# The edge list sorted inside the first diffusion group, edge values by indirect DMA, and GpSimd's sums placed after both splits

### What does this kernel compute?

```python
def diffusion(x, adj, alpha, w, d, fc_w, fc_b):
    h = einsum('bnd,ed->bne', x, fc_w) + fc_b
    a = sigmoid(alpha)[:, None]
    w_eff = w * clip(d, 0, 1) @ w.T
    for _ in range(8):
        ax = einsum('nm,bmd->bnd', adj, h)
        h = h + (1 / 8) * (a * 0.5 * (ax - h) + h @ w_eff - h + x)
    return h

def edge_attention(H, W_lin, W_val, a, W_out, A0, src, dst):       # A0 is adj
    Xq, Xv = heads(H @ W_lin.T), heads(H @ W_val.T)
    e = einsum('behd,hd->beh', leaky_relu(Xq[:, src] + Xq[:, dst], 0.2), a)
    e = e + log(A0[src, dst] + 1e-8)[None, :, None]
    attn = softmax of e over the edges that share a source
    Y = segment_sum(attn[..., None] * Xv[:, dst], src)
    return Y @ W_out.T

x = layernorm(x + diffusion(...))
x = layernorm(x + gcn_and_lstms(...))
x = layernorm(x + edge_attention(...))
x = layernorm(x + masked_self_attention(...))
```

### What was edited?

The diffusion setup loads the edge list too; GpSimd's first column sums wait for both of VectorE's splits, and the splits of x come behind the sums. VectorE's binomials are spread between the splits of the square.

```diff
 # setup, SyncE: src_i, ends_i, iota and place_col are loaded behind x, on order.loaded
 # setup, GpSimd
-            for b in range(GB):
+            def split(b):
                 pool.wait_ge(first_in[b], 16)
                 pool.tensor_copy(x_s[:, 0, b], x[:, b]).then_inc(first_hi, 1)
...
             pool.wait_ge(act_hi, 1)
-            pool.wait_ge(dve_lo, 1)
+            pool.wait_ge(dve_lo, 2)
             column_sums(0, at_s, 0)
+            split(0)
+            split(1)
             pool.wait_ge(act_hi, 2 + C)
             pool.wait_ge(dve_lo, 2 + C)
             column_sums(1, a2t_s, 2 * C - 1)
+            split(2)
+            split(3)
 # setup, VectorE
+            binomial(0)
             for c in range(C):
                 dve.wait_ge(act_hi, 2 + c + 1)
                 dve.tensor_tensor(a2t_s[:, 1, c], ps_a[:, c], f(a2t_s[:, 0, c]), ALU.subtract).then_inc(dve_lo, 1)
+                for s in (2 * c + 1, 2 * c + 2):
+                    if s < STEPS:
+                        binomial(s)
```

```diff
 # diffusion, SyncE, behind the loop
+            sp.wait_ge(edge_step, 7)
+            for i in range(2):
+                sp.dma_start(edges.rows[i].rearrange("(c p) -> p c", p=P), edges.col[:, :, i],
+                             allow_slow_non_contiguous=True).then_inc(edges.stored, 16)
 # diffusion, GpSimd, between the loop and the last group's splits
+            pool.wait_ge(edge_step, 8)
+            for c in range(EC):
+                pool.indirect_dma_start(out=edges.value[:, c:c + 1], out_offset=None,
+                                        in_=d["adj"].rearrange("n (m a) -> (n m) a", a=1),
+                                        in_offset=bass.IndirectOffsetOnAxis(ap=edges.place[:, c:c + 1], axis=0)
+                                        ).then_inc(edges.picked, 16)
 # diffusion, VectorE
+            def rank_edges():
+                less, src_row = scratch[:, 0], scratch[:, 1, 0]
+                dve.tensor_copy(src_row, order.src_i[:])
+                dve.tensor_copy(order.ends[:], order.ends_i[:]).then_inc(edge_step, 1)
...
+                for c in range(EC):
+                    last = dve.tensor_scalar(less[:, c], order.key_row[:], order.key_col[:, c:c + 1], None, ALU.is_lt)
...
+                dve.tensor_reduce(order.rank[:], less, AX.X, ALU.add).then_inc(edge_step, 1)
+                dve.wait_ge(edge_step, 4)
+                for c in range(EC):
+                    last = dve.tensor_scalar(scratch[:, 1, c], order.iota[:], order.rank[:, c:c + 1], None, ALU.is_equal)
+                last.then_inc(edge_step, 1)
+            def sorted_ends():
+                dve.wait_ge(edge_cols, 1)
+                dve.tensor_copy(edges.col[:], ps_out[:, 1, 0:2 * EC].rearrange("p (c i) -> p c i", c=EC)
+                                ).then_inc(edge_step, 1)
...
+                dve.tensor_copy(edges.place[:], order.flat[:]).then_inc(edge_step, 1)
+            def body(g, first):
+                if first:
+                    rank_edges()
+                base(g, 0)
...
+                    if first and b == 1:
+                        sorted_ends()
...
+            body(0, True)
+            with dve.Fori(1, NG) as g:
+                body(g, False)
 # diffusion, TensorE, behind the third base of group 0
+            def sort_edges():
+                pe.wait_ge(edge_step, 5)
+                perm = norm.sum[:, 1].rearrange("p c d -> p (c d)").rearrange("p (r e) -> p r e", r=EC)
+                for r in range(EC):
+                    for c in range(EC):
+                        last = pe.matmul(ps_out[:, 1, 2 * r:2 * r + 2], perm[:, c, r * P:(r + 1) * P],
+                                         order.ends[:, c], start=c == 0, stop=c == EC - 1)
+                last.then_inc(edge_cols, 1)
```

```diff
 # edge attention, the gathers' block, SyncE
+                sp.wait_ge(edges.stored, 2 * 16)
+                for i in range(2):
+                    sp.dma_start(row[:, i], edges.rows[i].rearrange("(a e) -> a e", a=1).to_broadcast([P, EDGES])
+                                 ).then_inc(rows_in, 16)
+                sp.dma_start(node[:], d["node"]).then_inc(rows_in, 16)
 # then iota, w twice, head_mask, a_col, w_out and ident on small_in, and the mask's load
 # edge attention, VectorE
-                attention_constants(dve, keep, loaded, t_step)
-                dve.wait_ge(adj_rows, 1)
-                dve.tensor_tensor(picked[:], ps[:, Q:Q + 2], dst_hot_t[:], ALU.mult).then_inc(step, 1)
-                dve.wait_ge(step, 1)
-                dve.tensor_reduce(a0[:], picked[:], AX.X, ALU.add).then_inc(step, 1)
...
+                dve.wait_ge(rows_in, 3 * 16)
+                for c in range(C):
+                    last = dve.tensor_scalar(gather[:, c, 1], row[:, 1], node[:, c:c + 1], None, ALU.is_equal)
+                last.then_inc(hot, 1)
+                dve.wait_ge(hot, 1)
+                for c in range(C):
+                    last = dve.scalar_tensor_tensor(gather[:, c, 0], row[:, 0], node[:, c:c + 1],
+                                                    f(gather[:, c, 1]), ALU.is_equal, ALU.add)
+                last.then_inc(hot, 1)
+                dve.wait_ge(small_in, 7 * 16)
+                dve.tensor_scalar(a_blocks[:], head_mask[:], a_col[:], None, ALU.mult)
+                dve.tensor_copy(w_s[:, 0], w[:]).then_inc(weights, 1)
+                dve.wait_ge(weights, 1)
+                dve.tensor_tensor(w_s[:, 1], w[:], f(w_s[:, 0]), ALU.subtract).then_inc(weights, 1)
+                def constants(t):
+                    if t == 0:
+                        dve.wait_ge(edges.picked, 16 * EC)
+                        dve.tensor_scalar(a0[:], edges.value[:], 1e-8, None, ALU.add).then_inc(step, 1)
...
+                    elif t == 2:
+                        attention_mask(dve, keep, loaded, t_step)
+                    else:
+                        attention_eps(dve, keep, t_step)
...
-                staggered(dve, ((0, z_low), (1, leaky), (2, logits)))
+                staggered(dve, ((0, z_low), (1, leaky), (2, logits)), constants)
 # edge attention, TensorE: the picking products go; in group 0 each gather waits for hot, each image for weights
```

More of the change, by code:

```diff
@@ L72, in wait_apart, with staggered @@
         eng.sem_inc(c.aside, 1)
-def staggered(eng, stages):
+def staggered(eng, stages, between=None):
     def slots(g, ts, first, final):
@@ L83, in slots @@
                     do(g, t - lag)
-    slots(0, range(GB), True, False)
+    for t in range(GB):
+        slots(0, range(t, t + 1), True, False)
+        if between:
+            between(t)
     with eng.Fori(1, NG) as g:
@@ L158, in start_pool, with __init__, diffusion_setup @@
         pool.memset(self.power[:], -0.5)
-def diffusion_setup(nc, d, keep):
+class Edges:
+    def __init__(self, nc, ctx):
+        sb = lambda n, s, t=F32: ctx.enter_context(nc.sbuf_tensor("e_" + n, s, t))
+        self.col = sb("col", [P, EC, 2])
+        self.place = sb("place", [P, EC], I32)
+        self.value = sb("value", [P, EC])
+        self.rows = nc.dram_tensor("edge_rows", (2, EDGES), F32).ap()
+        self.picked, self.stored = (ctx.enter_context(nc.semaphore("e_" + n)) for n in ("picked", "stored"))
+class EdgeOrder:
+    def __init__(self, nc, ctx):
+        sb = lambda n, s, t=F32: ctx.enter_context(nc.sbuf_tensor("e_" + n, s, t))
+        self.iota = sb("iota_edges", [P, EDGES])
+        self.place_col = sb("place_col", [P, C])
+        self.ends_i = sb("ends_i", [P, EC, 2], I32)
+        self.ends = sb("ends", [P, EC, 2])
+        self.src_i = sb("src_i", [P, EDGES], I32)
+        self.key_row = sb("key_row", [P, EDGES])
+        self.key_col = sb("key_col", [P, EC])
+        self.rank = sb("rank", [P, EC])
+        self.flat = sb("flat", [P, EC])
+        self.loaded = ctx.enter_context(nc.semaphore("e_loaded"))
+def diffusion_setup(nc, d, keep, order):
     at_s, a2t_s, ct_s, c2t_s, g_s, v_sum, x_s, x = keep
@@ L216, in _ @@
                 sp.dma_start(x[:, b], rows(d["x"][b])).then_inc(first_in[b] if b < GB else x_in, 16)
+            sp.dma_start(order.src_i[:],
+                         d["src"].rearrange("(a e) -> a e", a=1).to_broadcast([P, EDGES])).then_inc(order.loaded, 16)
+            sp.dma_start(order.ends_i[:], d["edge_ends"]).then_inc(order.loaded, 16)
+            sp.dma_start(order.iota[:], d["iota"][:, 0:EDGES]).then_inc(order.loaded, 16)
+            sp.dma_start(order.place_col[:], d["node"]).then_inc(order.loaded, 16)
             sp.wait_ge(x_in, 16 * (BATCH - GB))
+            sp.wait_ge(order.loaded, 4 * 16)
         @block.gpsimd
         def _(pool):
-            for b in range(GB):
+            def split(b):
                 pool.wait_ge(first_in[b], 16)
@@ L312, in _, with binomial @@
             dve.wait_ge(dve_w, 6)
-            for s in range(STEPS):
+            def binomial(s):
                 for k in range(STEPS - s):
@@ L430, in _, with diffusion @@
                         last.then_inc(pe_w, 1)
```

(193 more changed lines are left out.)

### What did one profiled run look like?

One profiled execution on the slowest core, in us unless ns is written; L12 is line 12 of the kernel. 1 busy time (PEld: TensorE's weight loads), 2 busy tenths in 40 slices (PEclk: granted clock), 3 DMA queues, 4 the chain that ended last, 5 costly groups with the idle time before them and its releaser, 6 DMA issues. The chain is left out here.

```text
span 1394.5 us, 22320 instructions
## 1 busy us (share of the span) xinstructions
PE 1209.6 (87%) x6848; PEld 930.9 (67%) x6848; DVE 872.8 (63%) x2322; ACT 678.6 (49%) x1494; POOL 335.5 (24%) x380
## 2 busy tenths in 40 slices
PE   3999999999688898899799788097968999999996
PEld 2689898979576797689589588086534555555552
DVE  7813434343345777877767767744547778888886
ACT  2212020202024553554555455134559998998994
POOL 5324242421211311411401201421530011111112
PEclk9999999999969999999999889599879999999998
DMA  7000000000110000000000000200000000000001
GB/s 194 1 31 24 8 23 8 23 8 0 36 53 1 1 1 1 0 0 0 0 0 0 0 1 1 86 1 0 0 0 1 1 16 9 15 15 8 16 16 31
DMA packets 25511, 21.93 MB, mean 16 GB/s; under 512 B 2406, under 2 KB 20332, under 8 KB 25324
## 3 DMA queue, kind: packets, MB, share of 16 engines
q1 hardware_dynamic: 25452, 21.20, 5.2%
HBM read 17.00 MB, written 4.19 MB: 15 GB/s over the span
## 5 line engine op out<-in xcount | busy, mean ns | idle before, releaser
L1725 DVE CUSTOM_DVE_ANT_0 t_prob<-t_banks,t_mask 128x512 f32<-128x512 f32 x256 | 165.9, 686 | 61.9 <-PE t_banks L1790 61.9
L1798 PEld LDWEIGHTS t_banks<-ident,t_prob 128*128 128x128 f32 x1024 | 111.6, 141 | 122.7 <-issue 48.4
L1686 ACT ACTIVATE t_prob<-t_prob,t_low 128x512 f32<-128x512 f32 x256 | 185.9, 729 | 0.5 <-DVE t_low L1725 0.5
L932 ACT ACTIVATE d_gates<-d_banks,d_gate_bias 128x264 f32<-128x264 f32 (+2 forms) x312 | 161.4, 571 | 49.5 <-PE d_banks L100 39.1
L1798 PE MATMUL t_banks<-ident,t_prob 128*128 128x128 f32 x1024 | 151.0, 280 | 6.1 <-DVE t_prob_turned L1734 4.1
L1694 ACT COPY t_prob_turned<-t_banks 128x512 f32<-128x512 f32 x192 | 111.6, 582 | 10.7 <-PE t_banks L1798 10.4
L519 ACT CAST base_split<-ps_base 128x512 fp32r<-128x512 f32 x32 | 18.8, 587 | 154.6 <-PE ps_base L100 154.6
L938 ACT ACTIVATE d_gates<-d_state 128x512 f32<-128x512 f32 (+2 forms) x88 | 45.7, 519 | 72.8 <-DVE d_state L1037 42.9
L98 PE MATMUL d_banks<-d_h_dozens,d_wih_split 128*128 128x264 f32 (+1 forms) x208 | 66.0, 317 | 15.9 <-DVE d_h_dozens L1009 9.9
L1790 PE MATMUL t_banks<-t_qk 32*128 32x512 f32 x512 | 73.9, 647 | 2.7 <-DVE t_low L1725 2.7
L149 DVE TENSOR_SCALAR x_all<-ln_sum,ln_mean_var,ln_rstd 128x128 f32 (+1 forms) x192 | 55.3, 352 | 32.5 <-POOL ln_rstd L141 32.1
(11 more groups left out here) (341 smaller groups left out, 3202.0 us busy)
## 6 DMA issues: line engine op xcount, KB each, us to landing
x_all<-in_x SPq DMA_DIRECT2D x16, 256.0 KB, 5.6
xt<-in_xT SPq DMA_DIRECT2D x16, 256.0 KB, 2.6
out<-x_all SPq DMA_DIRECT2D x16, 256.0 KB, 2.3
s_adjt<-in_adjT SPq DMA_DIRECT2D x1, 1024.0 KB, 6.0
s_adj<-in_adj SPq DMA_DIRECT2D x1, 1024.0 KB, 8.3
d_at<-in_adjT SPq DMA_DIRECT2D x1, 1024.0 KB, 5.5
d_wih<-in_WihT SPq DMA_DIRECT2D x1, 1024.0 KB, 5.1
e_adj<-in_adj SPq DMA_DIRECT2D x1, 1024.0 KB, 5.9
```

What stands on the lines that cost most here:

```text
L932: act.activation(gates[:, k % 2, GATE[gate], 0:columns(k)], ps[:, n % RING, 0:columns(k)], ACT.Tanh, bias=gate_b[:, p - 1, GATE[gate]:GATE ...
L1686: act.activation(prob[:, r % RING, h], prob[:, r % RING, h], ACT.Exp, bias=low[:, r % RING, h:h + 1], scale=-1.0, accum_out=sums[:, r // C ...
L1725: dve.tensor_tensor_reduce(prob[:, r % RING, h], ps[:, S + h], mask[:, r % C], 1.0, -BIG, ALU.add, ALU.min, low[:, r % RING, h:h + 1]).the ...
L1798: last = pe.transpose(ps[:, T + h % 2, k * P:(k + 1) * P], prob[:, r % RING, h, k * P:(k + 1) * P], ident[:])
```

### How long did it take before?

| what | before |
|---|---|
| time, median of 3 runs | 1396.18 us |
| the profiled execution's own time | 1396.35 us |
| its span in the trace | 1394.5 us |
| TensorE busy | 1209.6 us (87%) |
| VectorE busy | 872.8 us (63%) |
| ScalarE busy | 678.6 us (49%) |
| GpSimd busy | 335.5 us (24%) |

### What did the forecast say?

The prediction took the kernel to be bound by waits where the change acts, not by an engine's work. It summed 21 + 2 - 1 - 1 = 21 us, from 1396.2 to 1375 us, with a range of 1367 to 1382 us.

### Faster or slower?

Faster: a run takes 1.1% less time than it did.

The changed kernel takes 1376.87 us (median of 4 runs, 1376.32 to 1379.00) against 1395.05 us in the runs beside them: a ratio of 0.9887, with a 95% interval of 0.9849 to 0.9925, or 1.1% faster.

What follows compares the result with a forecast made beforehand.

Steps and rivals of the forecast that it cites:

- edge part, 20 us: Start of the edge attention: 21 us saved against the second z subtraction at 918.31, less 1 us for constants.
- setup part, 2 us: Diffusion setup: starting GpSimd's sums after VectorE's second split should give about 2 us.
- The ranking and the picking leave the stretch.: Between the dilated layer's last write and second z subtraction, 35.6 us: ranking, permutation products and adjacency products go.
- The loads, 6.2 us behind the last write.: Start of the edge stage: the loads stay, kept at 888.9 although fewer are waited for; last write at 882.71.
- The one-hot operations, 3.6 us.: VectorE after the loads: eight operations at 0.35 us at most, 1 us for a cold first one, to 892.5.
- Two gathers and a split, 5.0 us.: After the one-hot operations: two batches of gathers, each under 2.9 us, and one split, to about 897.5.
- 1 us back for constants between VectorE's slots.: Edge stage: scatter and mask constants fall between VectorE's first slots; 1 us given back for those that don't fit.
- 1 us for the unrolled group and the permutation; the ranking hidden.: Diffusion start: ranking hidden in VectorE's waits of up to 6.4 us; permutation products and unrolled group cost 1 us.
- GpSimd's two indirect transfers have slack.: The transfers that fetch the edge values were claimed to have slack; no cost was given in the sum.
- The way to the other side that the forecast feared: Last diffusion group: indirect transfers delay splits and norms, unrolled group stalls on code, over 24 us together; slower: chance 0.02.
- GpSimd's first sum collides with VectorE's second split: Diffusion setup: the first sum takes 4.3 us against 1.4 us for later ones, so it probably collides with that split.

### Why was the prediction right?

The forecast was 1375 us, 21 us less than before; the time is 1376.87 us, 18.2 us less than the 1395.05 us beside it: right in direction and nearly in size. The main cause is the shorter start of the edge attention. The stretch from the dilated layer's last write to VectorE's second z subtraction fell from 35.6 to 17.1 us, 18.5 of the 19.7 us by which the two profiled spans differ. With the edge part alone, the setup put back, the stretch was 17.6 us and the kernel 13.7 us faster (9.3 to 18.0 by its interval; 12.0 between the medians); with the setup part alone the ratio was 0.9991 (0.9970 to 1.0013).

That the sum came so near is partly luck. Its edge part, 20 us, was 1.5 us too large; its setup part, 2 us, was 1.1 us too small and rested on a wrong step; and the 2.2 us that the outputs of the diffusion lost had no term. The steps one by one:

- *The ranking and the picking leave the stretch.* Right. About half is the picking of the adjacency values: with it left out of the kernel before, and the ranking kept, the stretch fell by 9.6 us. Part of its price lay where the forecast didn't look: the forecast had VectorE work alone here, but GpSimd's 4.57 us subtraction for the picking held one VectorE comparison of 0.35 us for 4.58 us.
- *The loads, 6.2 us behind the last write.* They took 5.8 us.
- *The one-hot operations, 3.6 us.* They took 4.3 us: the first four alone 2.58 us, with GpSimd's splits of x beside them.
- *Two gathers and a split, 5.0 us.* 7.0 us, the term that was mis-sized most. The sixteen products of the first two gathers now take 5.62 us; the same sixteen took 3.90 us before. In the kernel before, sixteen picking products (6.26 us) ran ahead of them, while the granted clock rose from 0.50 (1.2 GHz) to 1.00. Now the gathers are TensorE's first work behind 21 us of idle and meet the 0.50 themselves. With the picking left out of the kernel before, they took 5.33 us. TensorE's timeline before and after:

```profile
907.66 6.26 PE L1367 MATMUL e_banks<-e_adj_split,e_src_hot 128*128 128x512 f32 x16 [12.19 <-PEq L1157]
913.75 3.90 PE L1376 MATMUL e_banks<-e_gather,e_x_split 128*128 128x512 f32 x16
```

```profile
891.59 5.62 PE L1420 MATMUL e_banks<-e_gather,e_x_split 128*128 128x512 f32 x16 [21.26 <-DVE e_gather L1365]
```

The windows of the kernel before, then of the changed one. Each line has the window, its length, the busy time (and number of instructions) of TensorE, its weight loads, VectorE, ScalarE and GpSimd, the granted clock, and the DMA engines' share and GB/s:

```profile
907.60:910.60 3.00, 2.94 (x7) 2.40 (x8) 2.97 (x2) 0.00 (x0) 0.00 (x0) 0.50 0.00 0
910.60:914.00 3.40, 3.40 (x12) 2.67 (x12) 0.81 (x4) 0.00 (x0) 0.00 (x0) 0.69 0.02 5
914.00:917.00 3.00, 3.00 (x14) 2.44 (x13) 2.93 (x4) 1.11 (x2) 0.00 (x0) 1.00 0.00 0
```

```profile
891.50:894.50 3.00, 2.91 (x7) 2.33 (x8) 0.80 (x4) 0.00 (x0) 0.00 (x0) 0.50 0.36 136
894.50:898.00 3.50, 3.50 (x20) 2.95 (x19) 2.00 (x4) 1.86 (x4) 1.23 (x1) 0.90 0.00 0
898.00:901.30 3.30, 3.30 (x23) 2.93 (x22) 3.22 (x7) 2.06 (x6) 1.60 (x2) 1.00 0.02 5
```

- *1 us back for constants between VectorE's slots.* Two scatter comparisons took 1.92 us ahead of the second z subtraction and held it by some 0.6 us. Later it costs nothing: the seventh subtraction comes 20.5 us earlier (934.59 to 914.13), the second 19.8.
- *1 us for the unrolled group and the permutation; the ranking hidden.* The ranking was hidden: it ran before the first base, where VectorE's wait for ScalarE was 6.38 us before and 0.80 us after. From the setup's end to the first output product it took 50.4 us instead of 51.3, but here the clocks differ: the granted clock was 0.97 over this stretch before and 1.00 after. At like clocks the stretch is 0.4 to 0.7 us longer with the group unrolled (51.7 to 52.0 against 51.3 us at 0.97, 50.4 against 49.8 us at 1.00), so the price of 1 us was near.
- *No term for the outputs of the diffusion.* They took 2.2 us longer (228.9 to 231.1) at a granted clock of 1.00 in both, with products of 394 ns instead of 389. Padding the changed kernel's tiles, on another chip, brought back 389 ns and 228.8 us, but no time that can be told apart; moving the tiles of the kernel before by 96 bytes left 390 ns. The cause is open.
- *GpSimd's two indirect transfers have slack.* Right. It spent 1.22 and 0.95 us on them at 304 to 307 us, both had landed by 309 us, and VectorE first read the values at 896.61 us. The way to the other side that the forecast feared, over 24 us for these transfers and the unrolled group's code, didn't come.
- *The setup: 2 us, because GpSimd's first sum collides with VectorE's second split.* The size was near (3.1 us in the profiles, 88.83 to 85.75), the step wrong. That split took 2.28 us before and after, and also with the sum started inside it; the sum was the one that waited. What shrank were the short operations on the diagonal blocks, which the splits of x had held up: 3.81 and 3.65 us for two groups of four before, 1.14 and 1.13 us after, and 3.81 and 3.65 us again with the setup put back. Kernel before, VectorE:

```profile
14.80 3.81 DVE L297 SCALAR_TENSOR_TENSOR s_adjt<-s_ident,s_be_col,s_adjt 128x128 f32<-128x128 f32 x4
18.53 3.65 DVE L302 SCALAR_TENSOR_TENSOR s_adj<-s_ident,s_be_col,s_adj 128x128 f32<-128x128 f32 x4
...
25.10 2.28 DVE L310 TENSOR_TENSOR s_a_split<-s_adj,s_a_split 128x2048 fp32r<-128x2048 f32 x1
```

Changed kernel, VectorE:

```profile
14.22 1.14 DVE L335 SCALAR_TENSOR_TENSOR s_adjt<-s_ident,s_be_col,s_adjt 128x128 f32<-128x128 f32 x4
15.28 1.13 DVE L340 SCALAR_TENSOR_TENSOR s_adj<-s_ident,s_be_col,s_adj 128x128 f32<-128x128 f32 x4
...
19.54 2.28 DVE L348 TENSOR_TENSOR s_a_split<-s_adj,s_a_split 128x2048 fp32r<-128x2048 f32 x1
...
27.58 9.04 DVE L356 SCALAR_TENSOR_TENSOR s_tk<-s_wp,s_tk 128x128 f32<-128x128 f32 x13
36.65 0.69 DVE L364 TENSOR_TENSOR a2t_split<-s_ps_a,a2t_split 128x512 fp32r<-128x512 f32 x1
37.26 2.02 DVE L356 SCALAR_TENSOR_TENSOR s_tk<-s_wp,s_tk 128x128 f32<-128x128 f32 x9
```

The second split ends 5.6 us earlier, the setup only 3.1. The rest is given back behind GpSimd's sums: 13 binomials take 9.04 us (0.70 each) while GpSimd works, the next 9 take 2.02 us (0.22 each) once it is done, and TensorE's wait for the split of the square grows from 2.3 to 5.5 us. Whether the setup's gain reaches the end is not shown: with the setup's part alone the interval reaches from 4.2 us less to 1.8 us more. With the edge part in both, the kernel took 1382.64 us with the setup put back and 1378.54 us with only the first sum started early, 4.1 us less; but in these two profiles only 2.1 us lie in the setup, and 3.7 us in the dilated layer, whose instructions are the same in both.

### What carries over to other kernels?

Look for stretches where one engine prepares alone, and move what depends on inputs only into an earlier stage with idle time; with the edge values fetched there by DMA instead of picked by products, this is where the 18.5 us came from. When the work that goes had also run ahead of the real products while TensorE's clock was low, count those at the lower clock: here 1.7 us for sixteen products. Short VectorE operations beside a run of GpSimd operations should not be priced at their own duration: here they took 0.70 us instead of 0.22 each, and a single one 4.58 us instead of 0.35.

### What did the runs show of the hardware?

A short VectorE operation can last as long as the GpSimd operation that it meets: a comparison of 0.35 us took 4.58 us when it started 0.14 us behind GpSimd's subtraction of 4.57 us. The other way round, VectorE's subtraction kept its 2.28 us and GpSimd's sum, started 0.22 us behind it, took 4.28 us instead of 1.42. In both cases the one that started second waited. The Trainium skill, "SBUF — State Buffer", section "Who interferes with whom", states that VectorE and GpSimd share a port pair that is an exclusive lock, and that a VectorE instruction which uses it (in a two-port mode, or with two inputs in SBUF) and a GpSimd instruction exclude each other: whichever issues first has the pair for the whole instruction. The traces agree, with these numbers.

Two indirect transfers of 128 single values each cost GpSimd 0.95 to 1.22 us and landed 2.3 to 2.6 us after their issue, far from the path that sets the end.
